# Issuing the row-of-maxima transfers from ScalarE's DMA queue instead of SyncE's

**Trace summary.** One profiled execution on the slowest core, in us unless ns is written; L12 is line 12 of the kernel. 1 busy time (PEld: TensorE's weight loads), 2 busy tenths in 40 slices (PEclk: granted clock), 3 DMA queues, 4 the chain that ended last, 5 costly groups with the idle time before them and its releaser, 6 DMA issues.

```text
span 276.7 us, 4908 instructions; the slowest of 8 cores (270.3 to 276.7 us)
## 1 busy us (share of the span) xinstructions
PE 243.1 (88%) x1803; PEld 159.1 (57%) x1803; DVE 167.3 (60%) x344; ACT 115.7 (42%) x234; POOL 81.3 (29%) x180
## 2 busy tenths in 40 slices
PE   0589899999997999998998988999999797874996
PEld 0645465353634545557864677786666575443884
DVE  2524994679767657665146898526677836488300
ACT  2024234445456647764522323544426644251431
POOL 4645111061322401631304753102012554502200
PEclk9999997799989999999999999999999959999799
DMA  6980995012004401180000012002330220000000
GB/s 149 266 251 0 125 257 208 1 49 71 3 1 139 167 0 41 13 314 0 1 2 0 0 47 69 0 2 75 109 86 5 66 93 2 0 0 2 0 19 19
DMA packets 12082, 18.36 MB, mean 66 GB/s; under 512 B 1623, under 2 KB 8987, under 8 KB 11803
## 3 DMA queue, kind: packets, MB, share of 16 engines
q1 hardware_dynamic: 12059, 18.06, 23.4%
HBM read 14.12 MB, written 0.26 MB: 52 GB/s over the span
## 4 chain that ended last, share of the span: by engine, by line
PE 66%; DVE 21%; issue 4%; DMA 4%; ACT 2%; POOL 1%; SPq 0%; DVEq 0%; ACTq 0%; POOLq 0%
PE PB L1086 23%; PE A L1086 14%; PE R L1086 12%; PE OA L1086 10%; DVE nmax L828 7%; DMA x<-in_x 2%; DMA qst<-mrow 2%; PE MI L1086 2%; DVE stat L744 2%; DVE tok L755 1%; DVE cmax L937 1%; DVE wide L938 1%; PE MI L1341 1%; DVE cqt L954 1%; DVE x L870 1%
## 5 line engine op out<-in xcount | busy, mean ns | idle before, releaser
L1033 ACT ACTIVATE ring<-A 128x512 f32<-128x512 f32 x96 | 52.1, 595 | 42.9 <-PE A L1086 33.7
L828 DVE TENSOR_REDUCE nmax<-R 128x1 f32<-128x512 f32 (+1 forms) x96 | 61.7, 684 | 10.8 <-PE R L1086 10.2
L1086 PE MATMUL R<-kst,qst 96*128 96x512 bf16 (+1 forms) x128 | 33.7, 336 | 3.3 <-DVE nmax L828 2.3
L1086 PE MATMUL A<-qst,kst 99*128 99x256 bf16 (+1 forms) x256 | 32.0, 255 | 2.4 <-DMA qst<-mrow 2.0
L647 POOL TENSOR_SCALAR mpart<-nmax 128x8 bf16<-128x8 f32 x16 | 3.2, 197 | 90.8 <-DVE nmax L828 55.9
L1086 PE MATMUL OA<-ring,vaug 128*32 128x256 f32 (+1 forms) x512 | 29.3, 347 | 0.0
L1086 PEld LDWEIGHTS A<-qst,kst 99*128 99x128 bf16 x256 | 18.8, 101 | 16.0 <-issue 4.5
L596 POOL TENSOR_SCALAR rstd<-mv 128x2 f32<-128x2 f32 (+1 forms) x12 | 2.4, 197 | 61.1 <-DVE mv L747 61.1
L1086 PEld LDWEIGHTS R<-kst,qst 96*128 96x128 bf16 x128 | 10.8, 98 | 16.3 <-DVE nmax L828 9.2
L1086 PEld LDWEIGHTS OA<-ring,vaug 128*32 128x32 f32 x512 | 13.7, 113 | 10.2 <-issue 5.8
L1068 ACT ACTIVATE wide<-wide 128x512 f32<-128x512 f32 x12 | 7.6, 631 | 16.7 <-DVE wide L938 16.7
(11 more groups left out here) (196 smaller groups left out, 448.6 us busy)
## 6 DMA issues: line engine op xcount, KB each, us to landing
w<-in_w SPq DMA_DIRECT2D x8, 512.0 KB, 5.7
ada_b<-in_ada_b SPq DMA_DIRECT2D x2, 1024.0 KB, 10.1
w_pqc<-in_pqc SPq DMA_DIRECT2D x2, 768.0 KB, 7.8
qst<-qpart SPq DMA_DIRECT2D x24, 64.0 KB, 2.6
rowv<-in_rowv SPq DMA_DIRECT2D x2, 640.0 KB, 7.6
kst<-kpart SPq DMA_DIRECT2D x18, 64.0 KB, 2.6
ada_a<-in_ada_a SPq DMA_DIRECT2D x2, 512.0 KB, 7.1
w_qk<-in_qk SPq DMA_DIRECT2D x2, 512.0 KB, 8.3
```

Of the source, the lines that this page charges most:

```text
L828: e.tensor_reduce(to, r, AX.X, ALU.max, negate=True).then_inc(s_max, 1)
L1033: e.activation(ring[:, m % RING, :], A[:, m % 2, :], ACT.Exp).then_inc(exp_done, 1)
L1086: return e.matmul(o, l, r, start=start, stop=stop, skip_group_check=True)
```

**Old kernel.**

| what | value |
|---|---|
| median of 3 runs | 277.76 us (275.76 to 277.97) |
| profiled execution, its own time | 278.74 us |
| span of its slowest core (core 1) | 276.7 us |
| spans of the 8 cores | 270.3 to 276.7 us |
| granted clock, core 1 / all cores | 0.963 / 0.963 to 0.987 |
| TensorE busy | 243.1 us (88%) |
| VectorE busy | 167.3 us (60%) |
| ScalarE busy | 115.7 us (42%) |
| GpSimd busy | 81.3 us (29%) |
| chain of waits | TensorE 66%, VectorE 21%, issue 4%, DMA 4%, ScalarE 2% |
| idle time of TensorE just before "scores" products | 2.4 us, of it 2.0 us until the DMA of a row of maxima |
| idle time of ScalarE just before the exponentials | 42.9 us, of it 33.7 us until TensorE's scores |

**Computes.**

```python
for each layer:
    xm = layernorm(x) * (1 + scale_a) + shift_a
    q, k, v = split(xm @ W_qkv)
    x = x + gate_a * (softmax(q k^T / 4) v) @ W_proj          # self-attention, 512 keys
    qc = layernorm(x) @ W_q;  kc, vc = split(context @ W_kv)
    x = x + (softmax(qc kc^T / 4) vc) @ W_cproj               # cross-attention, 64 keys
    h = gelu((layernorm(x) * (1 + scale_m) + shift_m) @ W_1)
    x = x + gate_m * (h @ W_2)
```

**Patch.** SyncE no longer issues the transfer of `mrow` into the query stacks. ScalarE issues it itself, directly behind the copy that writes `mrow`, with the same waits (its own copy's semaphore, and for the last four groups the end of an earlier group's scores). The list of steps, the 14 transfers and their semaphores are the same.

```diff
         @block.sync
                 elif step == "q_stack":
                     stack_queries(e, i[0])
-                elif step == "max_row" and i[0] not in DIRECT:
-                    g = i[0]
-                    c = chain(g)
-                    e.wait_ge(mr_ready, g + 1)
-                    if g >= B0:
-
-                        e.wait_ge(st_full, unit(g - B0 + A0 + 1, 0))
-                    m, n = max_rows(g)
-                    heads = slice(head(g, 0, 0), head(g, G - 1, SETS - 1) + 1, KC)
-                    ld(e, qst[ROWS:, heads, queries(c)], mrow[0:m, g % 2, 0:n], mr_in[g % 2])
         @block.scalar
                     if by_dma(g):
                         e.wait_ge(mr_in[g % 2], 16 * by_dma(g))
                     e.copy(mrow[0:m, g % 2, 0:n], MI[0:m, 0:n]).then_inc(mr_ready, 1)
+                    if g >= B0:
+
+                        e.wait_ge(st_full, unit(g - B0 + A0 + 1, 0))
+                    e.wait_ge(mr_ready, g + 1)
+                    heads = slice(head(g, 0, 0), head(g, G - 1, SETS - 1) + 1, KC)
+                    ld(e, qst[ROWS:, heads, queries(chain(g))], mrow[0:m, g % 2, 0:n], mr_in[g % 2])
```

**Outcome.** New time over old: 1.053, so slower.

The changed kernel takes 292.41 us (median of 4 runs, 291.55 to 293.33) against 277.87 us before on the same chip: ratio 1.053, 95% interval 1.048 to 1.059, so 14.5 us slower. The profiled execution took 292.84 us; its slowest core is core 6, with a span of 290.8 us (281.4 to 290.8 over the cores).

A forecast was written before the change was run, and what follows sets the result against it. The prediction took TensorE and, in the first layer, VectorE's row maxima as the bound. It summed 277.8 us + 3.7 us of exposed issues - 0.5 us from the loads = 281.0 us, range 276.5 to 285.5.

The forecast's parts named there:

- The issue costs the same on another engine: 14 row issues moved from SyncE to ScalarE: 0.73 us each, 10.3 us of ScalarE time, some 11 us with waits.
- the move saves nothing at the hand-over: Between copy and row transfer: almost nothing removed, since SyncE started its transfer 0.02 us after the copy on the chain.
- A third of the issue time is exposed, 3.7 us: ScalarE ahead of its exponentials: about a third of 11 us reaches the end, 3.7 us; much of the rest is slack.
- The loads come out even, less 0.5 us: SyncE's weight loads leave earlier: gains and losses on row transfers set against each other, less 0.5 us.
- the last pair of loads would leave right behind the key stacks: Second layer, SyncE's queue: the load pair at 218.04 us can follow the key stacks, which end at 205.3 us.
- the gain on the group 14 row: Second layer, row transfer at 217.29 us: may land in 1.95 us instead of 3.61, a gain of 1.66 us.
- the loss on the group 11 row: Second layer, row transfer at 206.97 us, on the chain: loads now beside it may cost back the same 1.66 us.
- the rows of the first layer: First layer: loads at 85 us can leave near 67 us, beside row transfers that have time in hand.
- The other side: Whole kernel: TensorE's queue hides every issue, earlier loads save 1.66 us without delaying rows, 276.1 us; no separate chance given.

**Why the direction was right and the size wrong.**

**The main cause.** A row here is the 6 KB transfer of one head group's maxima. The changed kernel is 14.5 us slower for two reasons, which nearly add up to it. First, the DMA issues keep ScalarE from its next exponentials, and TensorE needs them: with these issues alone added to the kernel before, as idle copies, it took 285.51 us against 277.42 us, 8.1 us more (5.5 to 11.1 by the interval). Second, SyncE, no longer stopped by the rows of maxima, sends weight loads just ahead of a row, and the row lands about when the loads have gone through: with SyncE made to wait until each row had landed, the changed kernel came down from 292.41 to 286.40 us, 6.0 us, or 5.2 us with each set against its own runs of before. Together this is 13.3 to 14.1 us.

**The issue costs the same on another engine.** Predicted 0.73 us each; measured a median of 729 ns on ScalarE, 734 on SyncE before. One was longer, the first, with 1.34 us in the profiled core. That the move saves nothing at the hand-over held for the rows on the chain; the row of group 2, which was not on it, had waited 1.6 us for SyncE, which was not idle but issuing the query stacks (58.20 to 62.00 us).

**A third of the issue time is exposed, 3.7 us.** This term was mis-sized; it measured 8.1 us. The prediction took ScalarE's small share of the chain (2%) as slack. But the small share only says that ScalarE was in time before. TensorE has two banks for scores and runs its list in order, so an exponential that is 0.7 to 1.3 us late can stop it at the next scores: the waits for exponentials of its operand loads (PEld) went from 4.2 to 8.6 us with the issues alone, and its products, which had waited for none among the listed waits, waited 3.0 us. And the first stall costs more than itself: with only the row of group 1 issued by ScalarE the kernel lost 3.9 us by the ratio (1.1 to 6.8), of which the idle time was 0.99 us in the profiled core; behind it the granted clock of the 12 us from 54 to 66 us was 0.58 on that core, where it was 1.00 before. On two cores of the changed kernel whose clock stayed at 1.00 in that stretch the first issue cost 1.3 to 1.5 us up to the next copy, on the other six 2.5 to 2.6 us. The Trainium skill, on the page "DMA: Bandwidth & Descriptors", section "Issuing engines are not separate DMA queues", calls the time that a sequencer takes to initiate a DMA usually small relative to the DMA itself. Here the issue was 0.73 us against 1.95 us to land, and it was the larger of the two costs.

**The loads come out even, less 0.5 us.** This step failed, and with its sign: they cost 5.2 to 6.0 us. That the last pair of loads would leave right behind the key stacks was right (217.83 us, the stacks' issues ending at 217.78). That the gain on the group 14 row (3.61 us before, 2.75 us after) would pay for the loss on the group 11 row was not: that one went from 1.95 to 4.48 us. The pair of loads that got 0.45 us ahead of the group 9 row was not seen at all, and that row took 5.58 us. And the rows of the first layer did not have enough time in hand: not only the three loads issued from 85 us on but all eight up to 117 us moved ahead, 4.5 MB issued at 63.84 to 68 us; the group 3 row behind them took 6.42 us, and TensorE was busy for 4.74 us of the 7 us to 79.

**What had protected the rows before.** SyncE issued the row and only then, 0.75 to 1.2 us later, the loads behind it. Sending the loads no earlier than the copy was not enough to restore it: with SyncE held only at the copy, load and row were issued in the same instant, 199.63 us, and the kernel stayed at 293.63 us, with other rows slow (6.18 us for group 7, where the loads of layer 1 now came beside it). So what counts first is whether loads reach the DMA engines ahead of the row or with it; a queue of its own does not spare the row. The same section of the Trainium skill says that DMAs of the scalar and sync engines run on the same 16 DMA engines and interleave. The trace agrees that they share the engines: a 6 KB row on a queue of its own, issued 0.45 us behind two loads of 512 KB, took 5.58 us, against 1.93 to 1.98 us with no load ahead; how finely they interleave no run here shows. With the loads moved early in the kernel before, on one queue with the rows, it took 293.59 us, so the collision needs no second queue.

**The other side.** The way named for no loss had every issue hidden and the freed loads taking 1.66 us off the chain. Neither came: the issues alone cost 8.1 us, and the loads were the second cost. The direction was right through the issue term alone; the term for the loads pointed the other way.

What stays open: why the first issue takes 1.2 to 1.6 us over the runs where the others take 0.73, and how the 8.1 us divide between stalls and the lower clock behind them. About half comes with the first issue (with that issue alone, the way from the first copy to the third grew from 16.8 us to 20.5 to 22.5 us); for the other 13 no run separates the two. The price of the loads holds a share of the clock too: on the profiled core it was 0.50 from 79 to 81 us, right behind the slow row of group 3.

**What to carry to other kernels.**

A DMA issue is work of the engine that issues it; before moving it, ask what that engine does next and who waits for that, not how busy the engine is or how small its share of the chain. A wait in an issuing queue may be the only thing that keeps bulk loads behind a small urgent transfer: when it is removed, say which loads leave earlier and which transfers they will meet. If loads must stay behind, let them wait for the landing, not for the data being ready.

**What the runs showed of the hardware that was not expected.**

A small transfer on a queue of its own waits behind bulk loads of another queue: 6 KB took 4.6 to 6.0 us over the eight cores when two loads of 512 KB (median 5.7 us to land) had been issued just ahead, against about 1.95 us alone. Its own queue may help somewhat: behind eight loads the row took 5.7 to 7.7 us from ScalarE's queue and 10.5 to 12.5 us from the queue of the loads, though the loads and the row left at different distances in the two kernels.

One idle time of TensorE of 0.99 us, in the kernel with only the first row issued by ScalarE, was followed by a stretch of 12 us at a mean granted clock of 0.58; before the change the same stretch was at 1.00 on all eight cores. It is not a rule: on two cores of the changed kernel idle times of 0.98 and 1.12 us at the same place were followed by 1.00 in the same stretch, and there the 14 us ahead had been at 0.76.
